# A decoder layer on one core: another order of the steps inside an attention quad, on TensorE and on VectorE

## What was changed

On TensorE, weighing the values and projecting the outputs move from behind the scores and the side parts to a place right behind the query job. On VectorE, the output lows and the additions to x move ahead of the maxima of the next quad. The loops of ScalarE, GpSimd and SyncE, and all operations and operands, stay as they are.

```diff
@@ -1100,20 +1100,20 @@
                     invert_sums(n)
                 if n + LEAD < NQ:
                     take_query(n + LEAD)
+                if n > 1:
+                    outputs_low(n - 2)
+                for m in range(KT):
+                    if k % BC == Y_SLOTS[m] and BC <= n < NQ:
+                        add_outputs(n // BC - 1, m)
                 if n + 1 < NQ:
                     negative_max(n + 1)
                 for w, part in wave_parts(DVE_MID_SLOTS, n):
                     dve_part(w, part)
-                if n > 1:
-                    outputs_low(n - 2)
                 if c == 0 and k % BC == 3:
                     wo_low(k // BC)
                 if c == 0 and k % BC == 1 and k // BC + 2 < NG:
                     for i in range(2 * (k // BC + 2), 2 * (k // BC + 3)):
                         mw_low(i, i, bank(ABSORB_BANK)[:, 4 * KVLR * (i % 2):])
-                for m in range(KT):
-                    if k % BC == Y_SLOTS[m] and BC <= n < NQ:
-                        add_outputs(n // BC - 1, m)
                 for w, part in wave_parts(DVE_SLOTS, n):
                     dve_part(w, part)
 
@@ -1665,15 +1665,15 @@
                 c, k = n // BQ, n % BQ
                 if n + LEAD < NQ:
                     queries(n + LEAD)
-                if n + 1 < NQ:
-                    scores(n + 1)
-                for w, part in wave_parts(PE_SLOTS, n):
-                    pe_part(w, part)
                 if n > 1:
                     weigh_values(n - 2)
                 for m in range(KT):
                     if k % BC == Y_SLOTS[m] and BC <= n < NQ:
                         project_outputs(n // BC - 1, m)
+                if n + 1 < NQ:
+                    scores(n + 1)
+                for w, part in wave_parts(PE_SLOTS, n):
+                    pe_part(w, part)
                 if 1 <= n <= NQ:
                     transpose_probs(n - 1)
                 for w, part in wave_parts(PE_END_SLOTS, n):
```

## The computation

```python
q = rms_norm(h @ q_a_w, q_a_ln_w) @ q_b_w            # 32 heads of 128 + 64
ckv = h @ kv_a_w                                     # c_kv 64, k_rot 64
kv = rms_norm(c_kv, kv_a_ln_w) @ kv_b_w              # k_pass 128, v 128 for each head
scores = (q_pass . k_pass + rope(q_rot) . rope(k_rot)) * scale    # causal
p = softmax(scores)
x = x + (p . v).reshape(b, s, 32 * 128) @ o_w
x = x + wkv(time_decay, time_first, layernorm(x), ctx_2048)
x = x + ffn(layernorm(x))                            # router, 8 experts, shared expert
```

## Baseline

| | |
|---|---|
| time, median of 3 runs | 1099.07 us (1093.18 to 1103.58) |
| profiled execution: its own time, its span | 1102.01 us, 1100.2 us |
| TensorE matmul busy | 961.4 us, 87% |
| VectorE busy | 680.5 us, 62% |
| GpSimd busy | 573.2 us, 52% |
| ScalarE busy | 497.2 us, 45% |
| mean granted TensorE clock | 0.935 |

### Its profile

The page is one execution under the profiler, slowest core; times in us unless marked ns, Lnnn a source line. Parts: engine busy times, 40 slices in busy tenths (PEclk is TensorE's granted clock), DMA queues, the critical chain, the costliest instruction groups (busy, mean ns, idle before and its releaser), DMA issues.

```text
span 1100.2 us, 17493 instructions
## 1 busy us (share of the span) xinstructions
PE 961.4 (87%) x5345; PEld 726.8 (66%) x5345; DVE 680.5 (62%) x1381; ACT 497.2 (45%) x1689; POOL 573.2 (52%) x541
## 2 busy tenths in 40 slices
PE   6999799999979989989978998988767789798975
PEld 3757567677757756766756665766546567587865
DVE  1256666666687797778786779787355762244431
ACT  1222255555554545555544554555445333244440
POOL 1111555455567676766665767676386664133330
PEclk9987799999999999998999999999978899899998
DMA  9995165475434324424423543421122112022326
GB/s 280 248 245 161 44 206 188 143 228 167 130 90 131 115 77 115 145 77 110 150 76 89 153 138 83 135 79 46 51 53 57 56 59 58 0 83 89 95 78 234
DMA packets 79354, 130.97 MB, mean 119 GB/s; under 512 B 10624, under 2 KB 47936, under 8 KB 79264
## 3 DMA queue, kind: packets, MB, share of 16 engines
q1 hardware_dynamic: 62800, 82.76, 27.5%
q0 software_dynamic: 16464, 47.10, 14.0%
HBM read 71.98 MB, written 41.06 MB: 103 GB/s over the span
## 4 chain that ended last, share of the span: by engine, by line
PE 49%; DVE 18%; POOL 13%; issue 11%; ACT 4%; DMA 4%; SPq 0%; DVEq 0%; POOLq 0%; ACTq 0%
PE ps L1392 44%; POOL qa L633 4%; DMA qs<-qt 3%; PE ps L1510 2%; POOL p L638 2%; DVE qt L841 2%; DVE nmax L847 2%; ACT p L1243 2%; DVE ps L1081 1%; DVE qa L838 1%; PE ps L1774 1%; DVE oTl L859 1%; DVE bb L950 1%; PE ps L1798 1%; POOL wfl L690 1%
## 5 line engine op out<-in xcount | busy, mean ns | idle before, releaser
L638 POOL TENSOR_TENSOR p<-p,pinv 128x512 f32<-128x512 f32 x128 | 133.1, 1040 | 206.5 <-DVE pinv L854 206.2
L1243 ACT ACTIVATE p<-ps,nmax 128x128 f32<-128x128 f32 x512 | 181.2, 367 | 114.1 <-DVE nmax L847 111.9
L633 POOL TENSOR_TENSOR qa<-qa,qs 128x512 f32<-128x512 f32 x128 | 163.4, 1277 | 48.3 <-DMA qs<-qt 48.0
L1392 PEld LDWEIGHTS ps<-ka,qa 128*128 128x128 f32 x1024 | 140.3, 198 | 3.8
L1392 PE MATMUL ps<-ka,qa 128*128 128x128 f32 x1024 | 138.9, 280 | 0.0
L1257 ACT ACTIVATE oTh<-ps 128x256 fp32r<-128x256 f32 x128 | 49.2, 384 | 186.3 <-PE ps L1392 186.3
L1392 PE MATMUL ps<-qn1h,mw 128*128 128x512 f32 x256 | 116.1, 454 | 10.0 <-DVE mw L761 6.9
L838 DVE TENSOR_TENSOR qa<-ps,rope 128x512 f32<-128x512 f32 x128 | 87.2, 681 | 51.9 <-PE ps L1392 51.4
L1392 PE MATMUL ps<-pT,ckv 128*64 128x256 f32 x512 | 85.7, 414 | 31.5 <-ACT pT L1250 31.2
L1243 ACT ACTIVATION_READ_ACCUMULATOR p<-ps,nmax 128x1 f32 x512 | 105.0, 205 | 0.0
L1392 PE MATMUL ps<-oTh,wo 128*128 128x512 f32 x256 | 98.8, 427 | 1.7 <-DVE oTl L859 0.9
(11 more groups left out here) (230 smaller groups left out, 1991.3 us busy)
## 6 DMA issues: line engine op xcount, KB each, us to landing
mw<-mws POOLq DMA_DIRECT2D x24, 1024.0 KB, 5.6
hs<-hrow SPq DMA_DIRECT2D x64, 258.0 KB, 9.4
qs<-qt SPq DMA_DIRECT2D x256, 64.0 KB
wo<-wos POOLq DMA_DIRECT2D x24, 512.0 KB, 4.1
mws<-mw SPq DMA_DIRECT2D x8, 1024.0 KB, 8.1
raw_m<-in_head SPq DMA_DIRECT2D x8, 896.0 KB, 6.2
raw_v<-in_head SPq DMA_DIRECT2D x8, 640.0 KB, 6.0
rows<-hs SPq DMA_DIRECT2D x39, 129.0 KB, 2.1
```

The source lines that it names most:

```text
L633: pool.tensor_tensor(query, query, qs[:, job % 2, :], ALU.subtract).then_inc(q_set, 1)
L638: pool.tensor_tensor(p[:, n % 3, :, :], p[:, n % 3, :, :], pinv[:, n % 3, :].unsqueeze(2).to_broadcast([128, HG, S]), ALU.mult).then_inc(s ...
L1243: last = act.activation(p[:, n % 3, hd, :], bank(S_BANK + n % 2)[:, hd * S:hd * S + S], ACT.Exp, bias=nmax[:, n % 2, hd:hd + 1], accum_out ...
L1392: return pe.matmul(out, lhsT, rhs, start=start, stop=stop, **kw)
```

## On the chip

New time over old: 1.1608, so slower.

The changed kernel takes 1276.7 us (median of 4 runs, 1270.7 to 1280.0) where the kernel before takes 1100.07 us (median of 4): a ratio of 1.1608, 95% interval 1.1536 to 1.1681. It is 16% slower. The instruction count is the same, 17493.

What follows compares the result with a forecast made beforehand. The prediction took TensorE to set the pace before and a loop through the engines, 5.75 us a quad against 5.3, to bound the changed kernel: 1099 + 58 (loop) + 38 (side work) = 1195 us, range 1145 to 1240.

Steps and rivals of the forecast that it cites:

- TensorE sets the pace: Attention stage: TensorE runs almost without a gap, about 5.3 us a quad, and only the order inside a quad moves.
- a loop maxima, exponentials, copy, weighing, scores closes in every quad: Attention loop across engines after the change: 5.0 us a quad, 6.5 us with projection, mean 5.75 against 5.3, +58 us.
- issue gap of 0.3 us: On TensorE, between weighing and the next scores: a gap of about 0.3 us, counted in the 5.0 us a quad.
- The period before: Attention stage of the kernel before: one quad takes about 100/19 = 5.3 us, already holding the interleaved side work.
- in the second half of a projection the quad costs the same as in the first, 6.5 us: TensorE, the two quads of four that project: six matmuls add 1.5 us to 5.0 us in each.
- the clock plays no part: TensorE's clock: the prediction gave no term for any change in it.
- side work adds 0.3 us a quad, 38 us: VectorE's and ScalarE's side parts delay the attention loop, as not all hides in the slack: 0.3 us a quad, +38 us.
- The way to the other side: ScalarE, freed early by weighing, lets exponentials catch up; few tenths of wait per quad go: 1085 us; faster by over 1%: 0.05.

## Review

### Why the prediction was wrong

The change made the kernel 177 us slower (1100.07 to 1276.7 us, ratio 1.1608), and the forecast was 1195 us with a range up to 1240. The main cause is a loop that closes in every quad (one batch with four heads; there are 128): TensorE now weighs right behind the queries, but the copied probabilities which it needs for that stand, on ScalarE, behind the exponentials of scores that TensorE has only just made. It waited 179.3 us for them instead of 31.2 us. With that copy alone moved ahead of the exponentials, the changed kernel took 1149.65 us, 127 us less. About half of the wait, 91.8 us, falls in one quad of four, where VectorE's query copy holds up the maxima that start the exponentials; this is the part that the prediction missed. With that query copy moved behind the maxima as well, the kernel took 1121.25 us, 155 us less.

- **That TensorE sets the pace and that no work is added**: right. TensorE was busy 961 of 1100 us, and all of the loss lies in the attention loop: the mean distance between the scores of two quads went from 5.14 to 6.56 us, 181 us over 127 distances.
- **That a loop maxima, exponentials, copy, weighing, scores closes in every quad**: right, and its terms were a little high. The prediction had 5.0 us and 6.5 us with a projection; quads without side work show 4.68 and 6.17 us. The prediction's issue gap of 0.3 us behind weighing was most of that: its 0.58 us from the start of weighing to the start of the next matmul already held the gap. This took about 0.32 x 128 = 41 us too much. The period before was taken as 5.3 us from 19 maxima in one stretch of 100 us, and is 5.14 us over all quads, 20 us too little on the loss.
- **That in the second half of a projection the quad costs the same as in the first, 6.5 us**: this step failed. It costs 9.1 us where nothing else is done, 9.55 us in the mean. In one iteration of four VectorE's query copy writes into the buffer that the same iteration's scores still read (take_query waits for s_done of quad n+1 when n % 4 is 2). That wait was there before, and was shorter, as scores came right behind the queries: VectorE idled 51.9 us in all ahead of the query copy, and 113.4 us now. Now the scores come behind weighing and projection, VectorE idles 3.80 us at the copy, and copy, low and addition (2.4 us together) run between the end of the scores and the maxima. (9.1 - 6.17) x 31 = 91 us; of the 2.93 us in one quad, 2.43 are the longer wait (3.65 us instead of 1.22), and 0.48 the weighing and the projection behind it, 2.56 us instead of 2.08, at a lower clock. With the query copy put behind the maxima in those iterations alone the kernel took 1182.56 us, 94 us less.
- **That the clock plays no part**: this failed too, as a term put at nothing. Behind the wait of 3.65 us the granted clock was 0.59 over the next four microseconds, between its two levels of 2.4 and 1.2 GHz, and 1.00 in the stretch with waits of 1.22 us; TensorE's busy time grew by 40.5 us in all. With the query copy moved it fell back to 964.9 us, so this cost hangs on that same wait. It is no further term of the sum below, as the distances between scores hold it. The Trainium skill, TensorE: Matmul & The Clock Gate, section "HAM oscillation — how this bites in real kernels", tells of TensorE dropping to its lower clock again at every tile whose wait for data is long. This trace agrees for the wait shown (0.59 behind 3.65 us), with a wait for another engine in place of a DMA, but not for every one: the scores behind the long wait took over 1.5 us in 19 of 32 units, and 1.3 us in the other 13.
- **That side work adds 0.3 us a quad, 38 us**: near. The mean of 6.56 us against (2 x 4.68 + 6.17 + 9.1) / 4 = 6.16 us of quads without side work is 0.4 us a quad, 51 us. Some 18 us of this are the clock: the scores behind the long wait took 1.85 us in the mean, and those of the next quad 1.28 us. That leaves about 0.26 us a quad.
- **Together**: 96 us forecast, less 41, plus 20, 91 and 13, is 179 us, against the 177 us measured. It closes because all terms but the first are read from the distances between scores, so it tests none of them; the moved query copy and the moved copy of the probabilities do.
- **The way to the other side, that ScalarE is freed early and its exponentials catch up**: ScalarE was freed (its wait ahead of the output highs fell from 186.3 to 73.5 us), but its exponentials wait for the maxima, 419.9 us instead of 114.1 us, and gain nothing.
- **Which half**: the prediction laid the loop to TensorE and the delay of the maxima to VectorE, without a price for each. TensorE's order alone cost 135 us, VectorE's alone 83 us, both 177 us. In the VectorE half alone the maxima, which start the exponentials, stand behind a low and an addition, in stretches on an engine that side parts keep full, and behind VectorE's wait for the output highs, 71.1 us instead of 29.4. How these share the 83 us stays open, and so do the last 21 us with both copies moved.

The Trainium skill, Perfetto Trace Analysis, section "Optimization Strategy", says that the same gap repeating on the engine that should be saturated can mean too few buffers. Here the wait in every fourth quad is of that kind by its form, since the query buffer holds two units and the copy waits for its readers; no run adds a buffer, and its cost went with the order alone (1182.56 us). The one of 1.22 us in every quad is not: with ScalarE's two steps exchanged and no buffer added, the wait for the copied probabilities fell from 179.3 us to at most 59.7 us, of which 51.8 are for something else.

### What to carry to other kernels

In a software-pipelined loop, moving a consumer ahead on one engine shortens the time in which its input may come, and the producers stand where they were: follow its input back through the other engines' program order, and if the chain passes through something that the moved engine makes just behind the consumer, a loop of one iteration closes. Go through every wait of each engine that the moved step now releases later, for each residue of the iteration number, since a buffer wait that falls in one iteration of four can cost as much as a wait that falls in all: here 91.8 us of TensorE's wait against 87.6 us in the three others together. Work that can cover a wait belongs behind the step that starts the wait, which is what the projection did behind the scores.

### What was not expected of the hardware

The lower clock amplified the longest wait: the stretch from weighing to the next query job took 555.26 to 560.43 = 5.17 us behind the idle 3.65 us, and 546.64 to 550.20 = 3.56 us one quad earlier with the same matmuls behind an idle 1.22 us. The eight score matmuls in it took 1.92 us instead of 1.05 us. The clock also did not follow the busy share of the whole kernel: the kernel with only weighing and lows moved waits 113.1 us for the copy and keeps TensorE busy for 82% of the span instead of 87%, yet its mean granted clock is no lower: 0.932 to 0.946 in four runs, where the kernel before had 0.923 to 0.942 in seven on the same chip.
